# Moving the split of the down weights to the end of VectorE's chunk

## What was changed

The call that makes `dn_low` for chunk c - 1 stood in chunk c between the hidden products and their low parts. Now chunk c makes `dn_low` of its own down weights, behind `gu_low` and ahead of the mixture term and the later layers' work. The instruction itself and the number of times that it runs stay the same.

```diff
             for c in range(PLAIN, ALL):
                 if c > PLAIN:
                     hidden_step(c - 1, 1)
                     hidden_step(c - 1, 0)
-                    down_low(c - 1)
                     hidden_low(c - 1, 1)
                     hidden_low(c - 1, 0)
                 if c == CHUNKS + 1:
                     x1(0, 0, 1)
                 recombine(c)
                 if PLAIN + 2 <= c + 2 < ALL:
                     gate_up_low(c + 2)
+                down_low(c)
                 if 0 <= c - MIX_FROM < BATCHES * TERMS:
                     mix_term(c - MIX_FROM)
...
             hidden_step(ALL - 1, 1)
             hidden_step(ALL - 1, 0)
-            down_low(ALL - 1)
             hidden_low(ALL - 1, 1)
             hidden_low(ALL - 1, 0)
```

## The computation

```python
def _gemma_mlp(x, gate_w, up_w, down_w):
    g = jnp.einsum('bsh,hi->bsi', x, gate_w)
    u = jnp.einsum('bsh,hi->bsi', x, up_w)
    return jnp.einsum('bsi,ih->bsh', jax.nn.gelu(g, approximate=True) * u, down_w)
...
x = x + _L0_cond_ref(...)   # sum of the experts' MLPs, weighted by the router
x = x + _L1_cond_ref(...)   # x W_base^T + b + LoRA
x = x + _L2_cond_ref(...)   # x (sum_g y_g weight_g * mask)^T + bias
x = x + _L3_cond_ref(...)   # the same with other weights
```

## The kernel as it stood

| what | before |
|---|---|
| median of 3 runs | 406.34 us (406.27 to 406.49) |
| the profiled execution's own time | 406.12 us |
| its span in the profile | 404.3 us |
| PE (TensorE matmul) busy | 390.2 us, 96% |
| DVE (VectorE) busy | 319.5 us, 79% |
| ACT (ScalarE) busy | 259.8 us, 64% |
| POOL (GpSimd) busy | 84.4 us, 21% |
| TensorE clock granted in the span | 9 in every slice, in tenths (9 is 90% or more) |

### One profiled run, no edit

The page is one execution under the profiler, slowest core; times in us unless marked ns, Lnnn a source line. Parts: engine busy times, 40 slices in busy tenths (PEclk is TensorE's granted clock), DMA queues, the critical chain, the costliest instruction groups (busy, mean ns, idle before and its releaser), DMA issues.

```text
span 404.3 us, 5875 instructions
## 1 busy us (share of the span) xinstructions
PE 390.2 (96%) x1729; PEld 317.2 (78%) x1730; DVE 319.5 (79%) x499; ACT 259.8 (64%) x471; POOL 84.4 (21%) x151
## 2 busy tenths in 40 slices
PE   8799899999999999999999999999999999999986
PEld 4578688888888888888778777888878888888864
DVE  3977988988988878888889888887996676656554
ACT  3765576777776675675677666567676666466534
POOL 2434122131131131131131112113112211110000
PEclk9999999999999999999999999999999999999999
DMA  5941122132132132132132122212111211100302
GB/s 131 323 157 42 39 88 82 39 93 80 41 101 68 41 105 65 41 105 66 40 105 66 39 65 69 77 39 79 39 41 52 65 42 41 41 13 14 118 0 104
DMA packets 19503, 28.83 MB, mean 71 GB/s; under 512 B 2448, under 2 KB 8976, under 8 KB 19472
## 3 DMA queue, kind: packets, MB, share of 16 engines
q1 hardware_dynamic: 18976, 27.93, 22.0%
q10 hardware_dynamic: 432, 0.53, 0.4%
q0 software_dynamic: 64, 0.00, 0.3%
HBM read 26.36 MB, written 2.10 MB: 70 GB/s over the span
## 4 chain that ended last, share of the span: by engine, by line
PE 83%; DVE 8%; DMA 3%; issue 3%; ACT 2%; POOL 1%; ACTq 0%; SPq 0%; DVEq 0%; POOLq 0%
PE acc L797 10%; PE acc L798 10%; PE acc L799 10%; PE gate L797 10%; PE gate L798 9%; PE gate L799 9%; PE up_even L797 4%; PE up_even L799 4%; PE up_even L798 4%; PE up_odd L799 4%; PE up_odd L797 4%; PE up_odd L798 4%; DMA x<-xT 2%; DVE h_low L591 1%; DMA gu_raw<-w_gate_up 1%
## 5 line engine op out<-in xcount | busy, mean ns | idle before, releaser
L326 POOL TENSOR_TENSOR gu_raw<-gu_raw 128x256 f32<-128x256 f32 x46 | 35.5, 772 | 266.4 <-DVE h_low L591 251.6
L385 ACT ACTIVATE gelu<-gate 128x512 f32<-128x512 f32 x96 | 58.4, 608 | 45.4 <-PE gate L799 44.9
L797 PE MATMUL acc<-h_high,dn_high 128*128 128x512 f32 x192 | 75.3, 392 | 5.2 <-DVE h_low L591 5.2
L797 PE MATMUL gate<-xb_high,gu_high 128*128 128x512 f32 x192 | 75.6, 394 | 1.8 <-DVE xb_low L540 0.9
L799 PE MATMUL acc<-h_low,dn_high 128*128 128x512 f32 x192 | 74.8, 390 | 0.0
L798 PE MATMUL gate<-xb_high,gu_low 128*128 128x512 f32 x192 | 74.8, 390 | 0.0
L799 PE MATMUL gate<-xb_low,gu_high 128*128 128x512 f32 x192 | 74.8, 389 | 0.0
L798 PE MATMUL acc<-h_high,dn_low 128*128 128x512 f32 x192 | 74.8, 389 | 0.0
L597 DVE TENSOR_TENSOR gate<-gate,t 128x512 f32<-128x512 f32 x46 | 32.2, 699 | 31.1 <-ACT p L421 31.1
L562 DVE TENSOR_TENSOR gu_low<-gu_raw,gu_high 128x896 fp32r<-128x896 f32 (+1 forms) x48 | 51.6, 1075 | 0.2
L797 PEld LDWEIGHTS acc<-h_high,dn_high 128*128 128x128 f32 x192 | 36.0, 188 | 14.9 <-issue 7.6
(11 more groups left out here) (134 smaller groups left out, 673.6 us busy)
## 6 DMA issues: line engine op xcount, KB each, us to landing
gu_raw<-w_gate_up SPq DMA_DIRECT2D x48, 256.0 KB, 2.8
dn_raw<-w_down SPq DMA_DIRECT2D x48, 128.0 KB, 2.0
g<-mix SPq DMA_DIRECT2D x16, 256.0 KB, 2.9
outT<-y SPq DMA_DIRECT2D x8, 256.0 KB, 2.0
x<-xT SPq DMA_DIRECT2D x2, 512.0 KB, 6.6
x<-xT ACTq DMA_DIRECT2D x2, 256.0 KB, 5.8
x<-xT SPq DMA_DIRECT2D x2, 256.0 KB, 6.1
m<-masks SPq DMA_DIRECT2D x1, 512.0 KB, 5.7
```

Of the source, the lines that this page charges most:

```text
L326: step(pool.tensor_tensor(gu_raw[:, s, E1:E3 + 1, :], gu_raw[:, s, U1:G0 + 1, :], gu_raw[:, s, U0:U0 + 1, :].to_broadcast([P, 2, P]), ALU. ...
L385: act.activation(gelu[:, t, :], (bank_x, bank_z)[t][:], ACT.Gelu_apprx_tanh).then_inc(gelu_done[t], 1)
L797: pe.matmul(out, w_high, v_high, start=start, stop=False, skip_group_check=True)
```

## Timing with the edit

About level: a run takes 0.46% more time than it did.

The changed kernel is slower: 408.38 us as the median of 10 runs (407.80 to 409.82), against 406.93 us (406.27 to 407.40) for ten runs of the kernel before; the ratio is 1.0046, with an interval of 1.0031 to 1.0060. The ratio is taken over all the runs: their means, 408.65 and 406.79 us, stand in it too, while the two medians alone give 1.0036. Three of the ten executions, at 409.65, 409.65 and 409.82 us, show a mean granted clock of 0.996; the other seven show 0.999 or 1.0 and took 407.80 to 408.63 us. The profiled execution (408.13 us, span 406.3 us) is one of the seven.

What follows compares the result with a forecast made beforehand. The prediction took TensorE to bound the kernel, with only its few gaps movable. Its terms, 0.7 + 0.66 - 0.16 + 0.1, gave about +1.3 us on 406.34: 407.6 us, between 406.5 and 408.3.

Steps and rivals of the forecast that it cites:

- the term for TensorE's lengthened waits for h_low: Chunks where VectorE runs without a gap up to h_low, plus one with the first mask: +0.7 and +0.1 us.
- the sum: Whole kernel: 0.7 + 0.66 - 0.16 + 0.1, about +1.3 us on 406.34 us.
- the LoRA chunks: Two chunks forming LoRA products: the moved instruction precedes VectorE's product, which GELU and TensorE follow; +0.33 us twice, +0.66 us.
- In most chunks the move is free: Ordinary chunks: VectorE idles before the hidden products, which hides the move; TensorE has no wait there and gains nothing.
- the last chunk: Last chunk: VectorE idles 1.98 us before its hidden product, so h_low starts right behind the cast, about 0.16 us sooner.
- four full chunks: Four of five h_low waits, VectorE without a gap: h_low begins some 0.17 us later each, +0.7 us for the four.
- The one more chunk, with the first mask: Chunk with the first mask: TensorE may get a short additional wait, counted as +0.1 us.

## Afterwards

### Why the prediction had the mechanism and came out short in its size

The prediction said slower, by 1.3 us, to 407.6 us with a range up to 408.3. It is slower, and for the reasons given, but the measured time of 408.38 us lies above the range. As a ratio the forecast was 1.0031 (407.6 over 406.34), and 1.0046 was measured, between 1.0031 and 1.0060.

The step that failed is the term for TensorE's lengthened waits for h_low (the low part of the hidden activations): the prediction put it at 0.8 us in five chunks, and the traces show 1.10 us in six. Two things came on top that the sum put at nothing: the clock of TensorE fell in three of the ten executions, and the kernel before, run beside the changed one, stood higher than the 406.34 us that the sum started from. The seven executions without a fall have a median of 408.13 us, so the three lift it by 0.25 us; but five later runs of the changed kernel, none with a fall, had 408.55 us, so the fall is not needed to leave the range.

**The main cause.** The instruction was moved within VectorE's row of work, and VectorE does its work in order, so all that stands behind the new place and ahead of the old one comes about 0.33 us later, unless VectorE idles in between. In six chunks it doesn't idle before the work that TensorE waits for, and in two more, the LoRA chunks, TensorE waits for something in between. With the old place restored in those eight alone, and the move kept in the other 38 of the loop, the kernel took 406.34 us, a ratio to before of 0.9997 (0.9988 to 1.0006): the loss comes from those eight. The Trainium skill says the same of the queue: in "PSUM — Partial Sum Buffer", section "Engine vs sequencer instructions", VectorE's queue is strictly first in, first out. The trace agrees: in the first LoRA chunk VectorE's product came 0.35 us later after the sum ahead of it than before, with the 0.34 us of the moved instruction (229.84 to 230.18) between them.

**In most chunks the move is free.** The prediction said that TensorE has no wait there that the move could shorten. That holds: with 38 chunks moved and the eight put back, the trace took 374.68 us from TensorE's first up product of the loop to the end, and the kernel before 374.77, while the last chunk alone gains 0.21 us. What the other 37 lose is thus some 0.1 us in all.

**Full chunks lose instead of gaining.** This step is the one that goes against the idea of the change. The instruction stood between the hidden products and their low part, which looks like a delay of 0.33 us for the low part. But VectorE had to wait there anyway for ScalarE's cast of the high part, so the instruction delayed the low part by only 0.16 us and used the rest of the wait. Moved ahead, it delays the hidden product by the full 0.33 us, and a rest of the wait for the cast stands bare: in the traces h_low began 1.53 us after the hidden product before and 1.37 us after it now. The prediction counted four full chunks at 0.17 us each, and those four measure 0.23, 0.17, 0.20 and 0.12 us, 0.72 us together, so this part was right. The one more chunk, with the first mask, it put at 0.1 us: nothing grew there, but behind the first identity sum, one chunk later, the wait grew by 0.19 us. And one place was missed, also 0.19 us: the chunk in which the mixture's weights are split 1024 columns wide, where TensorE's down product used to start 0.23 us after the matmul ahead of it, which is no wait, and now starts 0.33 us after it, with some delay in the matmuls behind it. That makes 1.10 us in six places for the 0.8 us of the sum. The much longer bare waits in the other chunks, 12.0 us in 26 places also with the eight chunks put back, cost nothing. With these six chunks put back alone the kernel took 407.29 us, and in its trace 1.04 us less than the changed kernel from TensorE's first up product of the loop to the end (375.31 for 376.35 us).

**The LoRA chunks.** The prediction said that the instruction now stands ahead of the product that ScalarE's cast, the GELU and then TensorE wait for, 0.33 us twice. Measured are 0.34 us twice; with the instruction at its old place in these two chunks alone, 0.69 us went away between the down products of chunks 25 and 31 (48.59 us in place of 49.28).

**The last chunk.** Predicted was a gain of 0.16 us, since VectorE idles there ahead of its hidden product; it was 0.22 us.

**What the sum left out.** It took each lengthened wait to cost its own length. The longest one, behind the router's steps, grew from 1.73 to 1.97 us, and behind it TensorE's clock can fall to half. In the one trace that caught it, of the kernel with the two LoRA chunks put back, TensorE had worked at full clock, waited 1.98 us, and then ran 3.4 us at a granted clock of 0.50. In twelve later runs of that kernel the six executions with a mean clock of 0.996 took 408.31 to 409.63 us and the six others 407.24 to 407.50. Of 32 executions of kernels with the lengthened wait, 14 stand at 0.996, among them three of the ten that the result rests on; of 33 executions with the instruction put back in that one chunk, and in others beside it, none. With that chunk and the LoRA chunks put back the kernel took 407.15 us, with all eleven executions at 0.999 or 1.0. The Trainium skill, "TensorE: Matmul & The Clock Gate", section "Part 1: The HAM clock gate", says that a gate sets TensorE's clock by how busy it has recently been, with the two levels 1.2 and 2.4 GHz; the 0.50 and 1.00 granted in this trace agree with the two levels.

It is not shown that the lengthened wait is needed for a fall. In 8 of 44 executions of the kernel before, run beside the experiments, the mean clock was 0.996 too, at 406.53 to 407.31 us, so a fall costs less there; no trace of one of them was taken, and where it falls in them stays open. One place to look is the wait ahead of the last chunk's down product:

```profile
391.58 0.47 PE L797 MATMUL acc<-h_high,dn_high 128*128 128x512 f32 x1 [1.80 <-DVE h_low L591]
```

It is 1.80 us in the kernel before and 1.58 or 1.59 us in the traces of all the others, because all of them keep the move in the last chunk. Behind it TensorE has 8.7 us of work left, with waits in between, so that a lower clock would have less to stretch than in chunk 4. That would fit, but it is not shown.

**The level.** The prediction added its 1.3 us to 406.34 us. Beside the changed kernel the kernel before took 406.93 us in ten runs, 0.59 us more. A part of such differences lies ahead of the first effect of the change: in the traces of all kernels TensorE's first up product of the loop starts between 26.37 and 27.42 us. Added to 406.93 us, the same 1.3 us would have given 408.2 us.

### What to carry to other kernels

An instruction that seems to stand in the way of a critical one may be filling a wait that the critical one has anyway; look at what ends last ahead of the critical instruction, here a cast on another engine, before moving the filler. The longest entry in a list of waits need not be the loss: here 11.8 us of VectorE's waits were free, and the loss lay in waits of TensorE that grew by 0.12 to 0.34 us each, two of them too short for the list. Work moved earlier on an engine in full use delays everything between the new place and the old one, so check chunk by chunk where that engine has no idle time and who waits for the instructions in between. Here one fixed place for all chunks was wrong: eight of the 46 chunks lost by the new one, the last gained, and to the others it made next to no difference.

### What was not expected of the hardware

A wait of TensorE of 1.98 us, behind a stretch of work at full clock, was followed in one traced execution by 3.4 us at half clock, and in another of the same kernel, with a wait of 1.97 us at the same place, by none. The fall costs more than the wait's own growth: from the down product of chunk 4 to that of chunk 25 the trace with the fall takes 160.08 us (45.13 to 205.21) and the one without it 158.46 (45.17 to 203.63), so 1.62 us, where the wait had grown by 0.24. In such a case a mean clock of 0.996 in the list of runs is the sign to look for, since a single profile may miss it.
